# Last mixture's routed experts of a four-layer decoder: rows stationary in the first product, bias by a picked table row, rows loaded six tiles ahead, and another order of the first loads

## The chip, the cores and the metric

The kernel runs on one core of one Trainium2 chip. The metric is the device time of one execution, in microseconds, given as the median of the runs. Engines are named PE (TensorE, with PEld its weight load), ACT (ScalarE), DVE (VectorE), POOL (GpSimd) and SP (SyncE, which here only issues DMAs).

## What is computed

A decoder of 8 sequences of 100 tokens, width 256, with four layers of self attention, cross attention and a feed-forward part, twelve stages in all, each followed by `x = layernorm(x + stage(x))`. The change is in the last stage, a mixture of experts, and in the first loads of the program. The last stage is, cut to what matters (E_R = 8 routed experts, H = 1024 hidden units, K = 2 experts per token, C = 256):

```python
def _L3_ffn_ref(u, g_shared, W1_s, b1_s, W2_s, b2_s, g_routed, W1_r, b1_r, W2_r, b2_r, centroids):
    def _experts_mlp(x, g, W1, b1, W2, b2):
        xn = _rmsnorm(x, g)
        h = jnp.einsum('btc,ech->bteh', xn, W1) + b1
        h = jax.nn.gelu(h, approximate=False)
        return jnp.einsum('bteh,ehc->btec', h, W2) + b2
    h_s = _experts_mlp(u, g_shared, W1_s, b1_s, W2_s, b2_s).sum(axis=-2)
    scores = jax.nn.sigmoid(u @ centroids)
    gpk, i_topk = jax.lax.top_k(scores, K)
    gk = gpk / scores.sum(axis=-1, keepdims=True)
    routed_all = _experts_mlp(u, g_routed, W1_r, b1_r, W2_r, b2_r)
    routed_topk = jnp.take_along_axis(routed_all, i_topk[..., None], axis=2)
    h_r = (gk[..., None] * routed_topk).sum(axis=-2)
    return u + h_s + h_r
```

## The kernel before

**The stages.** `program` loads the inputs, and then runs the twelve stages one after the other; each stage is a block of engine programs that is written out by hand, and the order of the work on an engine is the order of its code. Nothing reorders it. Between blocks all engines meet.

**The first loads.** SP issues five DMAs in a row (L4143 to L4147): `XT` (the tokens, features on partitions), the weights of stage 0 (`pack0`), `tables_sb`, `X` (the tokens, tokens on partitions) and `ctxT` (the context, 2888 KB). It then waits until `XT`, `tables_sb` and `X` are there. With that the block ends, and only then do the engines begin stage 0.

**The last stage.** `l3_ffn` first picks for each token two of the eight experts and gives each (token, expert) pair a row in a list that is sorted by expert (`Routes.vector_route`). POOL scatters the 1600 rows to DRAM (`l3f_rows`). The list is cut into 20 tiles of 128 rows; every tile belongs to one expert (its `owner`). While the shared experts run (`experts`), none of this is waited for. Then comes `routed_experts`, and after it `routed_tail`, which gathers two result rows per token, weighs them, adds them and normalises.

**`routed_experts`.** A tile is done in two units, one for each half of the hidden units: 20 tiles, 40 units `u`, tile `i = u // 2`. A unit's weights (1026 KB: W1 and W2 of 512 hidden units, and the bias) come by one DMA on SP's queue into one of four buffers (`landing`, two of them in the `ctxT` tensor, two named `l3f_expert`). All operands of TensorE are split into two numbers of reduced width, high and low, and each product is made of three: high with low, high with high, low with high. So per unit:

- DVE makes `w_high` of W1 (L3086), then `w_low` of W1 (L3088). ACT makes `w_high` of W2 (L3063), and POOL `w_low` of W2 (L3120). Each of these is 128 x 1024 numbers. `w_high` and `w_low` have two buffers.
- In every second unit PE turns the next tile's rows `x_rows` (L3012, two transposes), ACT makes `x_high` of them (L3058), DVE `x_low` (L3094).
- `first(u)`: for each of four groups of 128 hidden units six matmuls (L3024 to L3026), **weights stationary and 128 rows moving**. The result has hidden units on partitions, so ACT can add the bias in the Gelu itself (L3073, four instructions of 128 x 128).
- ACT makes `h_high` (L3077), DVE `h_low` (L3111), each 128 x 512.
- `second(u - 1)`: twelve matmuls (L3038 to L3040) with the hidden units stationary and 256 columns of W2 moving. After both units of a tile DVE copies the result (L3101), and SP stores it (L3000).

PE runs `first(u)` and then `second(u - 1)`. SP, in step `u`, waits for the split of W1, the split of W2 and the four Gelus of unit `u` (the bias lies in the buffer), loads unit `u + 4` (L2941), in even steps stores a tile, and in odd steps loads the rows of tile `i + 2` (L2986) into one of two buffers. These rows are turned in PE's step `2i + 3`, so the load has one unit of work between its issue and its use.

**`routed_tail`.** POOL issues 16 gathers (L3141), and only then the eight steps of `rstd_pool` (L135, L137). DVE adds the shares of sequence j (L3182), takes its statistics, and normalises sequence j - 2 (L122), which needs `rstd` of that one.

## Time and profile before

| | us |
|---|---|
| median of 3 runs | 2613.74 (2607.96 to 2623.17) |
| the profiled execution | 2616.16 |
| its span, first to last instruction | 2614.3 |
| stages 0 to 10 (0 to 2249) | 2249 |
| last stage, gate and shared experts (2249 to 2353) | 104 |
| routed experts (2353 to 2576) | 223 |
| tail (2576 to 2614.3) | 38.3 |

Over the span PE is busy 83%, PEld 64%, DVE 59%, ACT 43% and POOL 22%. These shares are averages over twelve stages with different limits. What the change can do is decided in the last two lines of the table and in the first 15 us. A time is read as start and duration in microseconds from the span's start. "PEclk" is the clock that was granted to TensorE, as a share of 2.4 GHz; only 1.00 and 0.50 occur within a short stretch, and anything between is a mixture. Matmul durations are modelled and overlap, so the cost of one is read from the distance between two starts.

### The profile page before, as it was taken

How to read it: one execution, taken by the hardware profiler on the slowest of the kernel's cores; microseconds unless marked ns; L12 is line 12 of the kernel's file. 1: busy time of each engine (PE TensorE's matmuls, PEld its weight loads, DVE VectorE, ACT ScalarE, POOL GpSimd, SP SyncE). 2: the span in 40 equal slices, each digit the busy share in tenths (PEclk: the TensorE clock that was granted, in tenths of full speed). 3: DMA queues.
4: the chain of work that ended last, by engine and by line, in shares of the span. 5: the costliest groups of instructions: out<-in, count | busy, mean ns of one | idle time of the engine just before them, and what ended most of it. 6: DMA issues, size and time to landing. Idle time of an engine off the chain costs nothing. (4 is left out here: it accounts for less than half of the span.)

```text
span 2614.3 us, 42273 instructions
## 1 busy us (share of the span) xinstructions
PE 2166.2 (83%) x14834; PEld 1685.9 (64%) x14834; DVE 1535.2 (59%) x3631; ACT 1121.6 (43%) x3143; POOL 586.0 (22%) x725
## 2 busy tenths in 40 slices
PE   5799674668999976869978868989996999798893
PEld 3566441226777754559956538879995566598883
DVE  4566648996556553556555554545554556556865
ACT  5566344452444433533311444523332366455652
POOL 0200017992000010010022420000003222213555
PEclk9899787899999986669977979979997899697987
DMA  3000012210000003314310014322210000245762
GB/s 110 9 2 2 33 67 76 64 63 33 1 1 1 1 31 115 111 62 165 116 41 0 5 31 122 92 95 92 92 43 35 5 8 4 92 155 174 228 212 87
DMA packets 58247, 174.92 MB, mean 67 GB/s; under 512 B 18327, under 2 KB 28155, under 8 KB 56008
## 3 DMA queue, kind: packets, MB, share of 16 engines
q1 hardware_dynamic: 56012, 169.23, 20.1%
q0 software_dynamic: 2048, 3.29, 0.4%
q8 instruction: 107, 1.75, 0.3%
q14 instruction: 80, 0.66, 0.1%
HBM read 154.11 MB, written 18.38 MB: 66 GB/s over the span
## 5 line engine op out<-in xcount | busy, mean ns | idle before, releaser
L2410 PE MATMUL ps<-l1a_zc,tables_sb 128*128 128x400 f32 x256 | 108.8, 558 | 95.2 <-POOL l1a_zc L2339 60.3
L2410 PEld LDWEIGHTS ps<-l1a_zc,tables_sb 128*128 128x128 f32 x256 | 47.3, 202 | 156.6 <-POOL l1a_zc L2339 88.3
L1912 ACT ACTIVATE l1x_probs<-ps,l1x_nmax 100x361 f32<-100x361 f32 x128 | 70.7, 558 | 164.5 <-DVE l1x_nmax L1987 164.5
L2350 POOL TENSOR_TENSOR l1a_dbx<-l1a_dx,l1a_rows 128x400 f32<-128x400 f32 x128 | 130.5, 1059 | 7.0 <-DMA l1a_rows<-l1a_rows_spilled 4.9
L2363 ACT ACTIVATE ps<-l1a_delta,weights 128x400 f32<-128x400 f32 x128 | 76.5, 598 | 81.1 <-DVE ps L2393 53.1
L1026 ACT ACTIVATE l3x_probs<-l3x_s_sb,l3x_nmax 100x361 f32<-100x361 f32 x128 | 75.3, 589 | 70.4 <-DVE l3x_nmax L1115 66.4
L1024 ACT ACTIVATE l0x_probs<-ps,l0x_nmax 100x361 f32<-100x361 f32 x128 | 70.7, 557 | 65.0 <-DVE l0x_nmax L1122 56.8
L3024 PE MATMUL ps<-l3f_routed_x_high,l3f_routed_w_low 128*128 128x128 f32 x320 | 95.5, 298 | 3.5 <-DVE l3f_routed_w_low L3088 1.7
L3025 PE MATMUL ps<-l3f_routed_x_high,l3f_routed_w_high 128*128 128x128 f32 x320 | 95.3, 298 | 0.0
L3026 PE MATMUL ps<-l3f_routed_x_low,l3f_routed_w_high 128*128 128x128 f32 x320 | 95.2, 298 | 0.0
L2602 PE MATMUL ps<-l2f_x_high,l2f_w_high 128*128 128x400 f32 x272 | 95.0, 349 | 0.0
L2603 PE MATMUL ps<-l2f_x_low,l2f_w_high 128*128 128x400 f32 x272 | 94.3, 347 | 0.0
L2601 PE MATMUL ps<-l2f_x_high,l2f_w_low 128*128 128x400 f32 x272 | 94.3, 347 | 0.0
L2393 DVE TENSOR_TENSOR_SCAN ps<-ps,l1a_dbx 128x400 f32<-128x400 f32 x86 | 84.6, 994 | 16.6 <-POOL l1a_dbx L2350 9.8
L1115 DVE CUSTOM_DVE_ANT_0 l3x_s_sb<-ps,l3x_mask_b 100x361 f32<-100x361 f32 x128 | 63.2, 531 | 46.6 <-PE ps L931 46.3
L3120 POOL TENSOR_TENSOR l3f_routed_w_low<-ctxT,l3f_routed_w_high 128x1024 fp32r<-128x1024 f32 x20 | 53.6, 2680 | 121.5 <-ACT l3f_routed_w_high L3063 121.5
L1399 PE MATMUL ps<-l2x_a_kept,l2x_a_taps 100*100 100x100 f32 x768 | 75.9, 258 | 2.9 <-DMA l2x_a_taps<-l2x_taps_spread 2.6
L2758 DVE SCALAR_TENSOR_TENSOR l2f_hg<-ps,l2f_biases,l2f_act_out 128x800 f32<-128x800 f32 x34 | 35.7, 1051 | 72.4 <-PE ps L2603 72.4
L1399 PEld LDWEIGHTS ps<-l2x_a_kept,l2x_a_taps 100*100 100x100 f32 x768 | 74.3, 174 | 5.5 <-DMA l2x_a_taps<-l2x_taps_spread 3.3
L1122 DVE TENSOR_REDUCE l0x_nmax<-ps 100x2 f32<-100x722 f32 x64 | 58.2, 909 | 32.3 <-PE ps L931 32.3
L1987 DVE TENSOR_REDUCE l1x_nmax<-ps 100x2 f32<-100x722 f32 x64 | 58.0, 906 | 29.2 <-PE ps L1842 29.1
L135 POOL TENSOR_SCALAR l1x_heads_all_vareps<-l1x_heads_all_meanvar 100x1 f32<-100x1 f32 x8 | 1.7, 217 | 324.5 <-DVE l1x_heads_all_meanvar L115 324.5
(714 smaller groups left out, 6754.5 us busy)
## 6 DMA issues: line engine op xcount, KB each, us to landing
ctxT<-l_ffn_units SPq DMA_DIRECT2D x20, 1026.0 KB, 5.7
l3f_expert<-l_ffn_units SPq DMA_DIRECT2D x20, 1026.0 KB, 5.5
l2x_a_taps<-l2x_taps_spread SPq DMA_DIRECT2D x8, 1912.5 KB
l2f_landing<-l_ffn_units SPq DMA_DIRECT2D x17, 771.0 KB, 6.0
l1a_rows<-l1a_rows_spilled SPq DMA_DIRECT2D x32, 400.0 KB, 3.5
l1f_gates<-l1f_gates SPq DMA_DIRECT2D x16, 800.0 KB, 4.1
l1f_positions<-l1f_staged SPq DMA_DIRECT2D x16, 621.9 KB
l1f_landing<-l_ffn_units SPq DMA_DIRECT2D x16, 512.0 KB, 3.5
```

The lines of the kernel that those rows point to most:

```text
L1026: last = act.activation(probs[:, n % 2, r, 0:KEYS], s_sb[:, h % 3, r % 2, :], ACT.Exp, scale=-1.0, bias=nmax[:, n % 2, r:r + 1], accum_out ...
L1399: last = pe.matmul(score_bank(r)[:, n, :], taps[:, j % 2, first:first + S], kept[:, g % 3, n, c:c + S], start=(c == 0), stop=(c == 2))
L2350: pool.tensor_tensor(dbx[:, n % BUFS, :], dx[:, j, m, :], rows[:, g % RING, 0, :], ALU.mult).then_inc(s.dbx_ready, 1)
L2363: act.activation(da(n), delta_h[:, m, j, :], ACT.Exp, scale=a_log[:, m, i:i + 1]).then_inc(s.da_ready, 1)
L2393: dve.tensor_tensor_scan(z(n), da(n), dbx[:, n % BUFS, :], 0.0, ALU.mult, ALU.add).then_inc(s.scan_done, 1)
L2410: pe.matmul(y_bank(m), st.ident, zc[:, n % DONE, :], start=(i == 0), stop=(i == NS - 1)).then_inc(s.sum_done, 1)
L2601: pe.matmul(out, r(w_lo), r(x_hi), start=start, stop=False)
L2602: pe.matmul(out, r(w_hi), r(x_hi), start=False, stop=False)
L2603: return pe.matmul(out, r(w_hi), r(x_lo), start=False, stop=stop)
L3024: pe.matmul(out, r(lo), r(x_high[i % 2][:, k, :]), start=(k == 0), stop=False)
L3025: pe.matmul(out, r(hi), r(x_high[i % 2][:, k, :]), start=False, stop=False)
L3026: last = pe.matmul(out, r(hi), r(x_low[i % 2][:, k, :]), start=False, stop=(k == KT - 1))
```

## The change

**Routed experts.** The first product is turned round: the rows (`x_high`, `x_low`) are stationary and 512 columns of W1 move, so a unit needs six matmuls with 512 columns instead of 24 with 128. The result now has rows on partitions. So the bias can't be added in the Gelu: a seventh matmul adds it, whose stationary operand `pick` (64 x 128, made by POOL once per tile) has ones in the two rows of the owner, and whose moving operand is a table `bias_parts` of the eight experts' biases, high parts in partitions 0 to 31 and low parts in 32 to 63. Gelu is one instruction of 128 x 512. Four PE transposes per unit (`turn_hidden`) bring the hidden units back onto partitions, and `h_high` and `h_low` are made from PSUM. ACT now makes `w_high` of W1 too, which DVE did. The pipeline is one step deeper: PE's step is `first(u)`, `turn_hidden(u - 1)`, `second(u - 2)`. SP no longer waits for the Gelu, and the rows have six buffers (in `XT`, which is free by then). The pack of stage 11 grows by the bias table and a column `who`; two small DVE instructions in the routing make `mine` from it.

**Tail.** The `rstd_pool` of sequence j - 3 stands behind the gathers of sequence j.

**First loads.** `pack0` is issued before `XT`; only `XT` and `tables_sb` are waited for at the block's end; `X` has a semaphore of its own on which DVE alone waits; `ctxT` is issued behind the block.

The core of the diff:

```diff
-            h_bank = lambda u, j: st.ps[:, 6 * (u % 2) + j // 2, j % 2 * P:(j % 2 + 1) * P]
+            h_bank = lambda u: st.ps[:, u % 2, 0:512]
+            turned_bank = lambda u: st.ps[:, 6 + u % 2, 0:J * P].rearrange("p (j t) -> p j t", j=J)
...
                 def load_rows(i):
-                    after(sp, s.x_turned, i - 1)
-                    sp.dma_start(x_rows[i % 2][:], routes.rows[i * P:(i + 1) * P, :]).then_inc(rows_loaded[i % 2], 16)
+                    after(sp, s.x_turned, i - ROW_SLOTS + 1)
+                    sp.dma_start(x_rows[:, i % ROW_SLOTS, :], routes.rows[i * P:(i + 1) * P, :]).then_inc(rows_loaded[i % ROW_SLOTS], 16)
...
                         sp.wait_ge(s.w1_split, u + 1)
                         sp.wait_ge(s.w2_split, u + 1)
-                        sp.wait_ge(s.gelu_done, 4 * (u + 1))
+                        if geglu:
+                            sp.wait_ge(s.h_split, u + 1)
                         routes.sync_load(sp, u + R)
...
-                    after(pe, s.gelu_done, 4 * (u - 1))
-                    for j in range(4):
-                        out = h_bank(u, j)
-                        for k in range(KT):
-                            lo, hi = w1(w_low, u, j // 2, k, j % 2), w1(w_high, u, j // 2, k, j % 2)
-                            pe.matmul(out, r(lo), r(x_high[i % 2][:, k, :]), start=(k == 0), stop=False)
-                            pe.matmul(out, r(hi), r(x_high[i % 2][:, k, :]), start=False, stop=False)
-                            last = pe.matmul(out, r(hi), r(x_low[i % 2][:, k, :]), start=False, stop=(k == KT - 1))
-                        if j % 2 == 1:
-                            last.then_inc(s.h_ready, 1)
+                    pe.wait_ge(s.pick_ready, i + 1)
+                    after(pe, s.hidden_done, u - 1)
+                    pe.matmul(h_bank(u), r(pick[i % 2][:]), r(bias_parts[:, h * 512:(h + 1) * 512]), start=True, stop=False)
+                    for k in range(KT):
+                        hi, lo = r(x_high[i % 2][:, k, :]), r(x_low[i % 2][:, k, :])
+                        pe.matmul(h_bank(u), hi, r(w1(w_low, u, k)), start=False, stop=False)
+                        pe.matmul(h_bank(u), hi, r(w1(w_high, u, k)), start=False, stop=False)
+                        last = pe.matmul(h_bank(u), lo, r(w1(w_high, u, k)), start=False, stop=(k == KT - 1))
+                    last.then_inc(s.h_ready, 1)
+
+                def turn_hidden(u):
+                    pe.wait_ge(s.hidden_done, u + 1)
+                    after(pe, s.h_split, u - 1)
+                    for j in range(J):
+                        last = pe.transpose(turned_bank(u)[:, j, :], hidden[u % 2][:, j, :], st.ident)
+                    last.then_inc(s.h_turned, 1)
...
-                for u in range(U):
-                    if u % 2 == 1 and u // 2 + 1 < N:
-                        turn_rows(u // 2 + 1)
-                    first(u)
-                    if u:
-                        second(u - 1)
-                second(U - 1)
+                for u in range(U + 2):
+                    if u < U:
+                        if turns_at(u) is not None:
+                            turn_rows(turns_at(u))
+                        first(u)
+                    if 1 <= u <= U:
+                        turn_hidden(u - 1)
+                    if u >= 2:
+                        second(u - 2)
...
+                for u in range(U + 2):
                     if u + 1 < U:
-                        cut_second(u + 1)
+                        cut_first(u + 1)
+                    if u < U:
+                        if turns_at(u) is not None:
+                            cut_rows(turns_at(u))
+                        raise_hidden(u)
+                    if 1 <= u <= U:
+                        cut_hidden(u - 1)
+                    if u < U:
+                        cut_second(u)
...
-                copy_results(N - 1)
+                for u in range(U + 3):
                     if u + 1 < U:
                         split_first(u + 1)
...
+                    if u >= 3 and (u - 3) % H == H - 1:
+                        copy_results((u - 3) // H)
...
+                    if 1 <= u <= U:
+                        split_hidden(u - 1)
...
-                for j in range(B):
-                    rstd_pool(pool, wide, s, j)
+                for j in range(B + GATHER_LAG):
+                    if j < B:
+                        for k in range(K):
+                            pool.indirect_dma_start(got[:, j, k, :], None, routes.results,
+                                                    bass.IndirectOffsetOnAxis(routes.row[:, j, k:k + 1], 0)).then_inc(gathered[j], 16)
+                    if j >= GATHER_LAG:
+                        rstd_pool(pool, wide, s, j - GATHER_LAG)
...
+                sp.dma_start(packs[stages[0]], dram[f"pack{stages[0]}"]).then_inc(pack_loaded[stages[0]], 16)
                 sp.dma_start(st.XT[:], dram["x_features"]).then_inc(start_loaded, 16)
-                sp.dma_start(packs[stages[0]], dram[f"pack{stages[0]}"]).then_inc(pack_loaded[stages[0]], 16)
                 sp.dma_start(st.tables[:], dram["tables"]).then_inc(start_loaded, 16)
-                sp.dma_start(st.X[:], dram["x_tokens"]).then_inc(start_loaded, 16)
-                sp.dma_start(st.ctxT[:], dram["ctx_features"]).then_inc(ctx_loaded, 16)
-                sp.wait_ge(start_loaded, 48)
+                sp.dma_start(st.X[:], dram["x_tokens"]).then_inc(x_loaded, 16)
+                sp.wait_ge(start_loaded, 32)
```

**ACT, in the middle of the routed experts.** Names are tiles (`w_high` the high part of a unit's weights, `x_high` of the rows, `hidden` the Gelu's result, `ps` PSUM); "waits" lists semaphores, `routing4` and `routing5` those of the weight loads. Before:

```order
1721 L3063 ACTIVATE l3f_routed_w_high0<-ctxT 128x2x512 [waits set13,routing4]
1722 L3073 ACTIVATE l3f_routed_hidden0<-ps,ctxT 128x128 [waits set9,set12]
1723 L3073 ACTIVATE l3f_routed_hidden0<-ps,ctxT 128x128 [waits set9] x3
1724 L3077 ACTIVATE l3f_routed_h_high0<-l3f_routed_hidden0 128x512 [waits set13,set10]
1725 L3063 ACTIVATE l3f_routed_w_high1<-ctxT 128x2x512 [waits set13,routing5]
1726 L3058 ACTIVATE l3f_routed_x_high1<-ps,weights1 128x128 [waits set9,set2]
1727 L3058 ACTIVATE l3f_routed_x_high1<-ps,weights1 128x128
```

Now:

```order
1717 L3102 ACTIVATE l3f_routed_w_high0<-l3f_expert2 128x2x512 [waits set22]
1718 L3098 ACTIVATE l3f_routed_w_high0<-ctxT 128x2x512 [waits set16,routing4]
1719 L3093 ACTIVATE l3f_routed_x_high0<-ps,weights1 128x128 [waits set16,set6]
1720 L3093 ACTIVATE l3f_routed_x_high0<-ps,weights1 128x128
1721 L3111 ACTIVATE l3f_routed_hidden1<-ps 128x512 [waits set19,set16]
1722 L3120 ACTIVATE l3f_routed_h_high0<-ps 128x512 [waits set22,set19]
1723 L3102 ACTIVATE l3f_routed_w_high1<-l3f_expert3 128x2x512 [waits set22]
1724 L3098 ACTIVATE l3f_routed_w_high1<-ctxT 128x2x512 [waits set16,routing5]
```

Per unit ACT now has two cuts of weights (L3102 for W2, which waits for `second(u - 2)`, and straight behind it L3098 for W1 of the unit after next), one Gelu and one cut of the hidden units.

**DVE, at the same place.** Before:

```order
3003 L3101 COPY l3f_routed_y_rows0<-ps 128x256 [waits set13]
3004 L3086 CAST l3f_routed_w_high0<-ctxT 128x2x512 [waits set9,routing4]
3005 L3088 TENSOR_TENSOR l3f_routed_w_low0<-ctxT,l3f_routed_w_high0 128x2x512 [waits set5]
3006 L3094 SCALAR_TENSOR_TENSOR l3f_routed_x_low0<-ps,weights1,l3f_routed_x_high0 128x128 [waits set3]
3007 L3094 SCALAR_TENSOR_TENSOR l3f_routed_x_low0<-ps,weights1,l3f_routed_x_high0 128x128
3008 L3111 TENSOR_TENSOR l3f_routed_h_low1<-l3f_routed_hidden1,l3f_routed_h_high1 128x512 [waits set11]
```

Now:

```order
3002 L3150 SCALAR_TENSOR_TENSOR l3f_routed_x_low0<-ps,weights1,l3f_routed_x_high0 128x128 [waits set7]
3003 L3150 SCALAR_TENSOR_TENSOR l3f_routed_x_low0<-ps,weights1,l3f_routed_x_high0 128x128
3004 L3169 TENSOR_TENSOR l3f_routed_h_low0<-ps,l3f_routed_h_high0 128x512 [waits set20]
3005 L3141 TENSOR_TENSOR l3f_routed_w_low1<-ctxT,l3f_routed_w_high1 128x2x512 [waits set9]
3006 L3174 COPY l3f_routed_y_rows0<-ps 128x256 [waits set22]
3007 L3169 TENSOR_TENSOR l3f_routed_h_low1<-ps,l3f_routed_h_high1 128x512 [waits set20]
```

The cast of W1 is gone from DVE, the wait for the weights' DMA with it, and the result's copy (L3174) stands behind the split of W1 (L3141) of the unit that is three ahead of the tile's last one.

**SP, the first instructions of the program.** Before:

```order
1 L4143 DMA XT<-x_features 128x1600
2 L4144 DMA weights<-pack 128x2048
3 L4145 DMA tables_sb<-tables 128x342
4 L4146 DMA X<-x_tokens 100x2048
5 L4147 DMA ctxT<-ctx_features 128x5776
6 L4140 UNCONDITIONAL_BRANCH
7 L4157 DMA weights<-pack 128x2564
```

Now:

```order
1 L4233 DMA weights<-pack 128x2048
2 L4234 DMA XT<-x_features 128x1600
3 L4235 DMA tables_sb<-tables 128x342
4 L4236 DMA X<-x_tokens 100x2048
5 L4230 UNCONDITIONAL_BRANCH
6 L4245 DMA ctxT<-ctx_features 128x5776
7 L4248 DMA weights<-pack 128x2564
```

The branch is the end of the block, at which SP waits; `ctxT` has moved behind it.

## Rows read from the trace of the kernel before

**Rows 1.** Page, part 4: the chain that ended last, by line.
```profile
DMA l3f_routed_x_rows<-l3f_rows 3%; PE ps L3026 1%; PE ps L3025 1%; PE ps L3024 1%; POOL l3f_got L3141 1%; PE ps L3038 0%; PE ps L3012 0%; PE ps L3040 0%; PE ps L3039 0%; POOL l3f_routed_w_low L3120 0%; DVE l3f_routed_w_low L3088 0%; SPq L2941 0%; ACT l3f_routed_hidden L3073 0%; DVE l3f_tail_all_resid L3182 0%; DVE l3f_tail_all_stats L113 0%
```
**Rows 2.** The chain in order of time, two tiles: start us, us, what.
```profile
2456.91 5.88 DMA l3f_routed_x_rows<-l3f_rows
...
2467.22 5.84 DMA l3f_routed_x_rows<-l3f_rows
```
**Rows 3.** Waits, 2353 to 2578: engine line waited for, total us, times, longest.
```profile
PE ps L3012 <- DMA l3f_routed_x_rows<-l3f_rows: 22.9, 15, 4.9
```
**Rows 4.** Windows: length, busy us, PEclk, DMA share, GB/s.
```profile
2353.00:2576.00 223.00, 197.94 (x1480) 193.28 (x1480) 160.40 (x180) 129.18 (x280) 108.38 (x40) 0.88 0.61 194
```
**Rows 5.** Timeline of PE, full clock: start us, us, engine, line, operation.
```profile
2341.75 0.35 PE L2601 MATMUL ps<-l3f_x_high,l3f_w_low 128*128 128x400 f32 x1
2341.93 0.34 PE L2602 MATMUL ps<-l3f_x_high,l3f_w_high 128*128 128x400 f32 x1
...
2396.25 0.44 PE L3012 MATMUL ps<-tables_sb,l3f_routed_x_rows 128*128 128x128 f32 x2 [1.78 <-DMA l3f_routed_x_rows<-l3f_rows]
...
2463.02 0.30 PE L3024 MATMUL ps<-l3f_routed_x_high,l3f_routed_w_low 128*128 128x128 f32 x1
...
2465.73 0.33 PE L3038 MATMUL ps<-l3f_routed_w_low,l3f_routed_h_high 128*128 128x256 f32 x1
...
2467.09 0.28 PE L3040 MATMUL ps<-l3f_routed_w_high,l3f_routed_h_low 128*128 128x256 f32 x1
```
**Rows 6.** Timeline of PE: two neighbouring matmuls at half clock.
```profile
2400.38 0.41 PE L3039 MATMUL ps<-l3f_routed_w_high,l3f_routed_h_high 128*128 128x256 f32 x1
2400.59 0.41 PE L3040 MATMUL ps<-l3f_routed_w_high,l3f_routed_h_low 128*128 128x256 f32 x1
```
**Rows 7.** Groups of ACT, 2455 to 2521: busy us, mean ns, idle before.
```profile
L3077 ACT ACTIVATE l3f_routed_h_high<-l3f_routed_hidden 128x512 fp32r<-128x512 f32 x13 | 8.2, 632 | 0.4
L3063 ACT ACTIVATE l3f_routed_w_high<-l3f_expert 128x1024 fp32r<-128x1024 f32 x7 | 7.4, 1061 | 1.7 <-PE ps L3040 1.7
L3058 ACT ACTIVATE l3f_routed_x_high<-ps,weights 128x128 fp32r<-128x128 f32 x12 | 3.8, 364 | 3.9 <-PE ps L3012 3.9
```
**Rows 8.** Timeline of POOL and DVE: POOL began first here.
```profile
2463.44 2.32 POOL L3120 TENSOR_TENSOR l3f_routed_w_low<-l3f_expert,l3f_routed_w_high 128x1024 fp32r<-128x1024 f32 x1 [2.43 <-ACT l3f_routed_w_high L3063]
...
2463.75 3.09 DVE L3088 TENSOR_TENSOR l3f_routed_w_low<-ctxT,l3f_routed_w_high 128x1024 fp32r<-128x1024 f32 x1
```
**Rows 9.** The same, near 2541: DVE began first here.
```profile
2541.45 1.22 DVE L3088 TENSOR_TENSOR l3f_routed_w_low<-l3f_expert,l3f_routed_w_high 128x1024 fp32r<-128x1024 f32 x1
2542.59 0.60 DVE L3094 SCALAR_TENSOR_TENSOR l3f_routed_x_low<-ps,weights,l3f_routed_x_high 128x128 fp32r<-128x128 f32 x2
...
2541.59 3.13 POOL L3120 TENSOR_TENSOR l3f_routed_w_low<-ctxT,l3f_routed_w_high 128x1024 fp32r<-128x1024 f32 x1 [5.50 <-ACT l3f_routed_w_high L3063]
```
**Rows 10.** Landing of the weight loads, a result store, and DVE's result copy.
```profile
DMA to landing us min/median/max: 5.3/5.6/6.2
...
2483.36 0.47 SPq L3000 DMA_DIRECT2D l3f_results<-l3f_routed_y_rows  x1
...
L3101 DVE COPY l3f_routed_y_rows<-ps 128x256 f32<-128x256 f32 x6 | 2.5, 412 | 0.0
```
**Rows 11.** Tail: last gather, DVE's wait, last shares; gathers, us to landing.
```profile
2598.70 1.01 POOL L3141 DMA_INDIRECT l3f_got<-l3f_results,l3f_row  x1 [0.30 <-issue]
...
2600.73 0.41 DVE L122 TENSOR_SCALAR X<-l3f_tail_all_resid,l3f_tail_all_meanvar,l3f_tail_all_rstd 100x256 f32<-100x256 f32 x1 [10.49 <-POOL l3f_tail_all_rstd L137]
...
2608.63 1.00 DVE L3182 SCALAR_TENSOR_TENSOR l3f_tail_all_resid<-l3f_got,l3f_share,l3f_tail_all_resid 100x256 f32<-100x256 f32 x2
...
l3f_got<-l3f_results,l3f_row POOLq DMA_INDIRECT x16, 2.9
```
**Rows 12.** Start: SP behind its wait; what the queue had moved by 8 us.
```profile
14.69 0.34 SPq L4157 DMA_DIRECT2D weights<-pack  x1
...
q1 hardware_dynamic: 463, 2.39, 83.1%
```

217 lines of the change are left out of this document (136 added, 81 removed).

## The prediction, made before the changed kernel was run

> **What bounds the kernel now.** I read the chain that ended last first. Its largest line is no engine at all: it is the load of `x_rows` [rows 1]. In order of time the chain takes such a load once in every tile of the routed experts, and two neighbouring ones start 10.31 us apart (2467.22 less 2456.91) [rows 2]. That is the period of a tile at full clock, 20 tiles. The waits say the same from PE's side: before the turning of the rows it stood idle 22.9 us in 15 tiles [rows 3]. Then the windows: the routed stretch takes 223 us with a mean granted clock of 0.88; as only 1.00 and 0.50 occur, TensorE ran at half speed for 2 x 0.12 x 223 = 54 us of it [rows 4]. One fall is close behind such an idle gap: PE stood idle 1.78 us before 2396.25 [rows 5], and at 2400.4 two matmuls stand 0.21 us apart [rows 6], where 256 columns take 0.12 at full clock ((2467.09 - 2465.73) / 11, first start to last start) [rows 5]. So three things are to be gained there: the wait for rows, the 24 short matmuls per unit, and perhaps some of the slow clock. Outside this stretch the change touches only the tail and the first loads; stages 0 to 10 are the same code, and I give them no change.
>
> **PE per unit.** Now: `first` takes 2.71 us (2463.02 to 2465.73), `second` 12 x 0.12 = 1.4 [rows 5]. New: seven matmuls with 512 columns. The trace has 400 columns at 0.18 us distance [rows 5]; in proportion 512 would be 0.23, and 128 columns cost 0.11 each, so no less than that. I take 0.23, 7 x 0.23 = 1.6 us. Four transposes: 0.44 for two with the modelled end is an upper bound of 0.22 each [rows 5], 0.11 as for any 128 columns the lower; I take 0.1, since the same rows as a plain 128-column step is nearest: 0.4 to 0.5 us. With the rows' turning (0.1 per unit) PE needs 1.6 + 0.4 + 1.4 + 0.1 = 3.5 to 3.7 us instead of 4.3. This saves little by itself; it is not the new period.
>
> **ACT per unit.** Two cuts of 1024 columns at 1.06, two instructions of 512 at 0.63, half of two row cuts at 0.36 [rows 7]: 2.12 + 1.26 + 0.36 = 3.7 us. A Gelu of 512 numbers from PSUM has no row; the copy of 512 (0.63) and the cut of 1024 (1.06) are its bounds, and I take 0.63, the same number of elements. Durations overlap a little at their ends, so 3.5 to 3.8. ACT is not the bound either.
>
> **DVE and POOL.** POOL's subtract of 1024 takes 2.32 us when it starts first, and DVE's, begun 0.3 later, then takes 3.09 and ends 1.08 behind POOL's end [rows 8]. When DVE starts first it takes 1.22, and POOL's takes 3.13 [rows 9]. The two exclude each other. DVE's instruction that reads PSUM and one operand in SBUF took its 0.60 for two beside POOL [rows 9]. In the new order ACT's cut of W2 releases POOL, and the cut of W1 that follows 1.06 later releases DVE, so POOL always starts first and DVE's split of W1 ends about 0.1 + 2.3 + 1.1 = 3.5 us after the cut of W2. `h_low` now reads PSUM, so it should no longer be held up. The Trainium skill (SBUF — State Buffer, Who interferes with whom) says that a VectorE instruction with two SBUF inputs contends with a GpSimd instruction that reads SBUF, and that one with at most one SBUF input does not. By that rule, the trace agrees (3.09 against 0.60).
>
> **The new loop through the engines.** Call E(u) the end of ACT's cut of W2 of unit u. From there: DVE's split of W1 of unit u + 2 at +3.5, signal 0.1, `first(u + 2)` 1.6, turn 0.4, `second(u)` 1.4, end of the pipeline and signal 0.25, cut of W2 1.06: E(u + 2) = E(u) + 8.3. That is one tile, 8.3 us.
>
> **The new loop through SP.** The bound of the rows is gone: six tiles ahead is over 40 us for a load of 6 us. The next wait on this queue is that of the weights. In even steps SP loads unit 2i + 4, then waits for the result copy of tile i - 1, and only behind this store does it load unit 2i + 5. The copy now stands one step later, behind the split of W1 of unit 2i + 3, so at E(2i + 1) + 3.5 + 0.41 [rows 10]. The store's issue takes 0.47, landing of the weights 5.6 (5.3 to 6.2) [rows 10]. So unit 2i + 5 is there at E + 10.0, while ACT would cut it at E + 8.3, right behind E(2i + 3). ACT waits s = 10.0 - x, where x is the tile's period; the cut (1.06), signal (0.1) and DVE's split (1.22, POOL is done by then) end at s + 2.4 behind E(2i + 3) instead of 3.5, the rest of the loop is 4.8. So x = s + 2.4 + 4.8 = 17.2 - x, x = 8.6 us. With 6.2 us to landing it is 8.9, with 5.3 8.45. The traffic per tile (2 x 1026 KB and two times 128 KB) is the same in 8.6 instead of 10.3 us, and DMA share would go from 0.61 to about 0.8, so I lean to the long end: **8.8 us per tile, 4.4 per unit**.
>
> **Sum for the routed stretch.** Start to the first matmul 4.8 as before (the rows' load, the turn, the cuts; the bias table is cut while that load runs). 39 periods of 4.4: 171.6. The last `first` and the deeper drain: 1.6 + turn 0.4 + `second` 1.4 + cut, split and last `second` 3.7 = 7.1. Slow clock: at half speed PE alone needs 7 x 0.43 + 12 x 0.21 + 5 x 0.2 = 6.5 us per unit, 13 per tile, against 8.8. The first spell (PE comes cold from the wait at 2353) costs 13 us x (1 - 8.8 / 13) = 4 to 5, and I allow one more spell, since the 1.8 to 2 us gaps are gone: 9. In all 4.8 + 171.6 + 7.1 + 9 = 192.5, against 223: **-30.5**.
>
> **Tail.** DVE stood 10.49 us before L122, because `rstd` of sequence 0 came behind the last gather [rows 11], and five sequences' shares queued behind that wait. Now DVE keeps pace, but five `rstd` steps stand ahead of the last gather. One takes 0.9 to 1.0 (from the end of the last gather, 2599.7, to L122 at 2600.73), so it starts 4.7 us later, at 2603.4 on the old clock. Its data land 2.9 us after that [rows 11], 2606.3; before, the last shares began at 2608.63 and the span ended 5.7 later. So 2606.3 + 5.7 = 2612.0, and a gather may be held up in between: **-2.2 to -2.9**, I take -2.5.
>
> **First loads.** SP came out of the wait at 14.69 [rows 12]. By 8.0 us the queue had moved 2.39 MB, and `XT`, `pack0` and `tables_sb` are 2.04 MB [rows 12]. If the loads finish roughly in order, only `X` (slowed by `ctxT`) was open from 8 us on. Upper bound of the gain 6.7, lower bound 0 (if `tables_sb` was the last one); I take **-5.5**. `X` is needed by DVE only when the first products are there. `ctxT` starts some 5 us later and is needed in stage 1, far behind. **Routing**: two small DVE instructions, **+0.3** at most. The larger pack of stage 11 loads during stage 10, free.
>
> Total: -30.5 - 2.5 - 5.5 + 0.3 = -38.2. The profiled execution took 2616.2 (span 2614.3 and 1.9 around it), so it would be 2578; the median shown is 2.4 below that execution, so I predict **2575.5**.
>
> **Rivals.**
> 1. *The weight loads become slow.* If overlapping loads take 7 us instead of 5.6, x = (4.4 + 7 + 7.2) / 2 = 9.3 us per tile, 10 us more: 2585. For it: loads would be issued in pairs 2 to 3 us apart. Against it: share 0.61 leaves room. It widens the range.
> 2. *The clock falls more often.* PE now waits some 0.8 us in every 4.4 us instead of 1.8 us in 10.3. If half the time were slow, 39 units take 39 / (0.5 / 4.4 + 0.5 / 6.5) = 205, the stretch 217 and the whole 2600. If it is slow throughout: 39 x 6.5 + 12 = 265, +42 in the stretch, 2648. It decides at two thirds of the time at half clock (equal to before), and at four fifths the kernel is slower by over 0.5%. For it: the clock of the stretch is unsteady already (0.88). Against it: with PE at half speed PE has work without a gap, and after such stretches the clock came back in the trace. This is the case on the other side. The Trainium skill (TensorE: Matmul & The Clock Gate, A second HAM failure mode: psum-queue depth-cycling) says that frequent short idles between groups of matmuls can make the clock swing; the trace neither shows nor excludes it for gaps under 1 us.
> 3. *The loops have more slack than I think* and PE or ACT bound at 3.7 us: 39 x 3.7 = 144, 27 less: 2548.
> 4. *The rows were only where the wait showed*, and the period stays near 10 us for a cause that I don't see: 39 x 5.0 + 21 = 216, 2599.
>
> **Chances.** Forecast with its own range 2560 to 2592: 0.62. Rival 1 beyond that (to 2600): 0.11. Rival 2: 0.07 for half to four fifths slow (2600 to 2625), 0.05 for more. Rival 3: 0.08. Rival 4: 0.07. The range that should hold 8 in 10 is 2555 to 2602. A measurement of this kernel tells 0.5% (13 us) from no change. Faster by more than that (under 2600.7): 0.62 + 0.11 + 0.08 + most of rival 4 = 0.86; same 0.09; slower 0.05.
>
> **What would show it.** In the profile after: no wait of PE for `x_rows` beyond the first; two starts of L3049 in neighbouring tiles 8.4 to 9.2 us apart at full clock, and seven matmuls with 512 columns in 1.6 us; DVE's L3141 at about 2.2 to 3.1 us when behind POOL; ACT waiting for a weights DMA in odd units only; SP's odd loads 2 us behind the split of W2; the last gather at about +24 us in the tail; SP past its first wait at 8 to 9.5 us. The forecast is wrong if the mean clock of the stretch is under 0.8, if PE's L3049 waits for a DMA in every unit, or if stages 0 to 10 move by more than a few us.

## The result and the profile after

The changed kernel takes 2696.8 us (median; 2694.4 to 2701.9 in 4 runs), the kernel before 2618.5 beside it (2608.0 to 2625.7, 4 runs). The ratio is 1.031, 95% interval 1.026 to 1.035: slower, where the prediction had said 2575.5 with a range to 2602.

The profiled execution after has a span of 2699.8 us, against 2614.3. A sum in three pieces shows where the 85.5 us are:

| piece | before | after | difference |
|---|---|---|---|
| start to the first load of rows for the routed experts | 2353.1 | 2355.4 | +2.3 |
| from there to the end of the last copy of results | 223.2 | 308.3 | +85.1 |
| from there to the end | 38.0 | 36.1 | -1.9 |

So it is the routed experts alone. The windows of the profile after (length, busy us with counts of PE, PEld, DVE, ACT, POOL, granted clock, DMA share, GB/s) answer to [rows 4]:

```profile
2355.00:2664.00 309.00, 209.71 (x960) 168.27 (x960) 136.91 (x142) 134.89 (x201) 111.22 (x60) 0.77 0.44 140
```

PE's busy time grew by only 12 of the 85 us (209.7 against 197.9), DMA share fell from 0.61 to 0.44, the clock from 0.88 to 0.77. Something makes everybody wait. PE's waits between 2355 and 2665 name it (us in total, times, longest):

```profile
PE ps L3046 <- POOL l3f_routed_pick L3198: 92.5, 19, 5.4
PE ps L3037 <- DVE l3f_routed_bias_parts L3177: 5.0, 1, 5.0
PE ps L3069 <- POOL l3f_routed_w_low L3200: 1.5, 1, 1.5
PE ps L3046 <- DVE l3f_routed_w_low L3141: 1.4, 1, 1.4
```

The wait for rows [rows 3] is gone, as forecast. In its place stands a wait of 4.9 us in each tile but the first: the bias matmul (L3046) waits for `pick`, the table row that POOL copies for the tile. Why it is late, the timeline over all engines shows near 2521 (start us, us, engine, line, operation, idle before it and what ended that):

```profile
2518.62 2.37 DVE L3141 TENSOR_TENSOR l3f_routed_w_low<-l3f_expert,l3f_routed_w_high 128x1024 fp32r<-128x1024 f32 x1 [3.16 <-ACT l3f_routed_w_high L3098]
...
2520.67 1.06 ACT L3102 ACTIVATE l3f_routed_w_high<-ctxT 128x1024 fp32r<-128x1024 f32 x1 [0.60 <-PE ps L3071]
...
2521.80 2.17 POOL L3200 TENSOR_TENSOR l3f_routed_w_low<-ctxT,l3f_routed_w_high 128x1024 fp32r<-128x1024 f32 x1 [1.89 <-ACT l3f_routed_w_high L3102]
2522.71 2.35 DVE L3141 TENSOR_TENSOR l3f_routed_w_low<-l3f_expert,l3f_routed_w_high 128x1024 fp32r<-128x1024 f32 x1 [0.59 <-ACT l3f_routed_w_high L3098]
2523.93 1.28 POOL L3198 CAST l3f_routed_pick<-l3f_mine 64x128 fp32r<-64x128 f32 x1
...
2525.47 0.76 PE L3046 MATMUL ps<-l3f_routed_bias_parts,l3f_routed_pick 64*128 64x512 f32 x1 [4.83 <-POOL l3f_routed_pick L3198]
2526.16 0.79 PE L3049 MATMUL ps<-l3f_routed_w_low,l3f_routed_x_high 128*128 128x512 f32 x1
2526.75 0.63 PE L3050 MATMUL ps<-l3f_routed_w_high,l3f_routed_x_high 128*128 128x512 f32 x1
2527.18 0.63 PE L3051 MATMUL ps<-l3f_routed_w_high,l3f_routed_x_low 128*128 128x512 f32 x1
```

W1 of the even unit (the first DVE row) was ready at 2521.0. But POOL writes `pick(i)` only when it comes to unit 2i, so behind its split of W2 of unit 2i - 1. That split waits for ACT's cut of W2 (L3102), and the cut waits for PE's `second(2i - 3)`, the last thing PE does before it wants `pick(i)`. Thus the work of two units that were meant to overlap stands in a row once per tile. The chain that ended last is this loop (start us, us, what); its next round is 14.88 us later:

```profile
2520.67 1.07 ACT l3f_routed_w_high L3102
2521.74 0.07 issue
2521.80 2.17 POOL l3f_routed_w_low L3200
2523.98 1.24 POOL l3f_routed_pick L3198
2525.22 0.24 issue
2525.47 0.76 PE ps L3046
...
2535.55 1.07 ACT l3f_routed_w_high L3102
```

Two details in the timeline. `pick` takes 1.28 us, although the first one, which ran alone, took 0.28:

```profile
2355.58 0.28 POOL L3198 CAST l3f_routed_pick<-l3f_mine 64x128 fp32r<-64x128 f32 x1 [55.45 <-POOLq L2557]
```

DVE's split of W1 had been waiting since 2522.71 for POOL to be done (the exclusion of [rows 8]); when POOL's split ended at 2523.97, DVE came first, and the copy came behind it (2525.06 to 2525.21). And PE, back from 4.83 us of idling, runs at half clock: L3050 and L3051 stand 0.43 us apart, where they stood 0.23 apart at 2518.15 to 2518.38, before the gap. The mean distance of two neighbouring result stores stands for the period of a tile, (2658.6 - 2387.2) / 18 = **15.08 us**; before it was (2570.6 - 2376.2) / 18 = 10.80:

```profile
L3027 SPq DMA_DIRECT2D l3f_results<-l3f_routed_y_rows x19: 343/344/348, 2387.2 to 2658.6; - x19
```

I use this measure (18 distances of 19 stores) for all kernels below. It has a flaw in the new order: when the last of these stores comes, TensorE has no first product left to do, so the 18th distance is short (10.3 us here, 9.7 in filler, 4.1 to 4.5 in the others). It makes the mean some 0.3 us too small (0.8 in rows_two), in the new kernels alone. Against the forecast, and against the kernel before, the 17 full distances count. Their mean and their median, a tile as it mostly was, read from the same stores:

| kernel | mean of 18 | mean of full ones | median of full ones |
|---|---|---|---|
| before | 10.80 | 10.80 | 10.1 |
| rows_six | 9.74 | 9.74 | 9.64 |
| changed | 15.08 | 15.36 | 15.61 |
| filler | 13.41 | 13.62 | 14.22 |
| rows_two | 17.23 | 18.00 | 17.96 |
| pick_early | 8.94 | 9.20 | 9.01 |
| no_pick | 8.82 | 9.09 | 9.00 |
| store_late | 9.03 | 9.30 | 9.00 |
| rows_first | 8.85 | 9.13 | 8.69 |
| rows_first_np | 8.94 | 9.22 | 9.05 |

Each line is one trace. Where mean and median part, a few tiles were long, often at a lower granted clock.

### The profile page after: what moved, and what is told of

Read it like the earlier page. It is cut to its first block and busy times, and to the rows that moved or that the text cites. A ratio compares the mean times of both kernels' runs of the same rounds, so it can differ in the third digit from the quotient of the medians.

```text
span 2699.8 us, 41176 instructions
## 1 busy us (share of the span) xinstructions
PE 2185.7 (81%) x14314; PEld 1665.9 (62%) x14314; DVE 1512.4 (56%) x3594; ACT 1128.3 (42%) x3064; POOL 591.2 (22%) x745
## 5 line engine op out<-in xcount | busy, mean ns | idle before, releaser
L3046 PE MATMUL ps<-l3f_routed_bias_parts,l3f_routed_pick 64*128 64x512 f32 x40 | 25.5, 637 | 93.9 <-POOL l3f_routed_pick L3198 92.5
L3169 DVE TENSOR_TENSOR l3f_routed_h_low<-ps,l3f_routed_h_high 128x512 fp32r<-128x512 f32 x40 | 27.3, 684 | 103.3 <-ACT l3f_routed_h_high L3120 103.3
L3111 ACT ACTIVATE l3f_routed_hidden<-ps 128x512 f32<-128x512 f32 x40 | 23.9, 597 | 127.2 <-PE ps L3051 127.2
L2727 ACT ACTIVATE l2f_hg_high<-l2f_hg 128x800 fp32r<-128x800 f32 x34 | 29.7, 873 | 100.9 <-DVE l2f_hg L2761 100.9
```

## The experiments

**Theory Q**: `pick` in POOL's queue is the cause, and the rest of the prediction holds. **Theory C**: the clock alone keeps the new shape slow. **Theory S**: the new shape itself costs more than summed. Ratios are to the kernel before, run beside each (medians 2615.9 to 2617.0 us).

### The picked row one step earlier (pick_early)

```
 for u in range(U):
     i = u // H
-    if u % H == 0:
-        after(pool, s.h_ready, H * (i - 1))
-        pool.tensor_copy(r(pick[i % 2][:]), routes.mine[:, i:i + 1]...
+    if u == 0 or (u % H == H - 1 and i + 1 < N):
+        n = 0 if u == 0 else i + 1
+        after(pool, s.h_ready, H * (n - 1))
+        pool.tensor_copy(r(pick[n % 2][:]), routes.mine[:, n:n + 1]...
```

> The changed kernel, but POOL makes the picked row of tile i+1 one step earlier, ahead of the split of W2 of the odd unit of tile i, not behind it. Theory Q (queue): the time was lost because the picked row of each tile stood behind POOL's split of W2, so that the first product of every even unit waited 4.8 us. Then PE's wait for the picked row is gone, the clock of the stretch comes back to 0.85 or more, the stretch from the first rows load to the last copy of results takes 190 to 205 us instead of 309, and the whole 2575 to 2592. Theory C (clock): PE pauses in every unit anyway and stays at half clock for more than half of the stretch: clock under 0.8, stretch 240 to 265, the whole 2630 to 2655. Theory S (shape): the seven matmuls with 512 columns or the turning of the hidden rows cost more than I summed: no wait for the picked row, clock fine, but the tile at 10 us or more, the whole 2600 or more.

Measured: 2580.1 us (2576.4 to 2587.8), ratio 0.986, interval 0.983 to 0.989. PE's waits in the stretch, and its window:

```profile
PE ps L3046 <- DVE l3f_routed_x_low L3150: 17.5, 18, 1.8
PE ps L3037 <- DVE l3f_routed_bias_parts L3177: 4.9, 1, 4.9
PE ps L3046 <- DVE l3f_routed_w_low L3141: 4.9, 6, 1.6
...
2353.00:2550.00 197.00, 167.29 (x962) 135.38 (x960) 117.82 (x143) 133.80 (x201) 110.59 (x60) 0.96 0.66 219
```

The wait for `pick` is gone, the clock is 0.96, first load of rows to last copy takes 2549.7 - 2355.5 = 194.2 us, a tile (2544.7 - 2383.8) / 18 = 8.94, or 9.2 by the full ones. One instruction a few lines further up is worth 4.3% of the kernel. Q stands; C (0.80 or less) and S (10 us per tile) fall. What sets the period now is the loop through SyncE, in the chain of waits:

```profile
2438.68 5.60 DMA l3f_expert<-l_ffn_units
2444.28 0.02 issue
2444.30 1.07 ACT l3f_routed_w_high L3098
2445.38 0.02 issue
2445.40 0.04 DVE l3f_routed_w_low L3141
2445.44 1.11 issue
2446.54 0.42 DVE l3f_routed_y_rows L3174
2446.97 0.02 issue
2446.99 0.35 SPq L3027
...
2447.61 6.24 DMA ctxT<-l_ffn_units
```

2447.61 less 2438.68 is 8.93 us: weights land, cut and split of W1, copy of results, store, next odd load. (The 1.11 "issue" is the rest of DVE's 1.22.) The copy of tile i stands behind the split of W1 of unit 2i + 5, four units behind the tile's last one and not three, as the section on the change has it; that is the unit whose weights the load before brought. So this loop closes without TensorE.

### No copy of the row at all (no_pick)

```
-pe.wait_ge(s.pick_ready, i + 1)
-pe.matmul(h_bank(u), r(pick[i % 2][:]), r(bias_parts[...
+pe.matmul(h_bank(u), r(routes.mine[:, i:i + 1].to_broadcast([64, P])), r(bias_parts[...
```

> The changed kernel without the copy of the picked row: the bias matmul takes its stationary side straight from the table of owners, one column of 64 partitions repeated 128 times. Theory Q: POOL does only its split of W2 as before the change, PE's wait of 4.8 us per tile is gone, the same 2575 to 2592 as with the early pick. If the early pick still holds POOL or the access that DVE and POOL share for its 1.24 us on the path, this kernel is up to 19 x 1.24 = 24 us faster than the early pick; if it lies in POOL's free time, within 3 us. Theory C: 2630 or more here too. A repeated column as the stationary side has no row yet: if loading it is slow, L3046 and what follows it would be 0.2 us or more longer than the other matmuls of its group.

(The copy is gone from POOL's code as well, and `mine` is written in the number format of the matmul.)

Measured: 2577.9 us (2574.0 to 2585.6), ratio 0.986 (0.983 to 0.989), 8.82 us per tile. The mean is 0.12 us per tile less than with the early copy, but most tiles take 9.0 in both. So the early copy costs nothing that these traces could tell: it is done while POOL would be idle. The repeated column as the stationary side costs nothing either; the matmul takes 498 ns on average in both kernels. Not the copy was dear, but its place.

### The pause filled with matmuls (filler)

```
+if h == 0 and i >= 1:
+    for _ in range(24):
+        pe.matmul(st.ps[:, 4 + i % 2, 256:512], r(pick[(i - 1) % 2][:]), r(bias_parts[:, 0:256]), ...)
 pe.wait_ge(s.pick_ready, i + 1)
```

> The changed kernel, with the pick where it is, but TensorE runs 24 matmuls of 256 columns, whose result nobody reads, in every even unit before it waits for the picked row. It splits the loss into the wait itself and the clock. They take 24 x 0.12 = 2.9 us at full clock and 5.0 at half, and fill most of the 4.8 us. Theory QC (the wait and, behind it, the half clock that the pause brings): with the pause filled the granted clock of the stretch is 0.95 or more instead of 0.77, a tile takes 8.2 + 3.9 = 12.1 us, 12 to 13, the stretch 245 to 265, the whole 2635 to 2655. Theory Q alone (the wait is all of it, the slow matmuls lie in its shadow): 15.1 us per tile as before, 2697 within 8. If the extra matmuls only lengthen TensorE's work: over 2705.

Measured: 2661.2 us (2 runs), ratio 1.016 (1.012 to 1.021), (2620.8 - 2379.5) / 18 = 13.41 us per tile, clock 0.92. PE did the 24 matmuls and then waited 0.5 us at most for the same `pick`:

```profile
PE ps L3049 <- POOL l3f_routed_pick L3201: 9.4, 18, 0.5
...
2355.00:2627.00 272.00, 238.40 (x1411) 200.80 (x1410) 133.00 (x136) 130.28 (x196) 111.48 (x59) 0.92 0.48 156
```

With 24 x 19 matmuls more, the kernel is 36 us faster than the changed one. So of the 15.08 - 8.94 = 6.1 us that a tile lost, 1.7 came back by the clock alone. This is a lower bound of what the half clock behind the pause costs, since it was not gone: tiles alternate between 12.7 and 14.2 us, and in the long one of 2515.8 to 2530.1 the clock from 2516 to 2518 was 0.53. The windows of the changed kernel and of pick_early give the rest. For the same matmuls PE was busy 209.7 us and 167.3, and idle 99.3 and 29.7. Of 112 us lost, 42 are slower work and 70 are waiting, so I estimate 2.3 us of the 6.1 for the clock and 3.8 for the wait itself. The changed kernel's chain says nearly the same: its even `first` takes 3.61 us (2525.47 to 2529.08), its odd one at full clock 2.02 (2531.63 to 2533.65), and the four transposes behind them 0.85 and 0.44, together 2.0 more. I had expected 12 to 13 us per tile, a clock of 0.95 and 2635 to 2655 for the whole, and missed all three; my sum there took `first` at 1.6 us and left out the split of the rows, see below.

### Rows six ahead alone, in the old kernel (rows_six)

```
-x_rows = [sb(f"x_rows{i}", [P, D]) for i in range(2)]
+x_six = st.XT[:].rearrange("p k b t -> p (k b t)")[:, 0:6 * D]...
...
-if h == 1 and i + 2 < N:
-    load_rows(i + 2)
+if h == 1 and i + 6 < N:
+    load_rows(i + 6)
```

> The kernel before with one edit: the rows of a tile are loaded six tiles ahead, not two. The prediction's first step says that the wait for the rows sets the period of 10.31 us. If so, the wait (22.9 us in 15 tiles) goes and nothing takes its place at once: the stretch falls from 223 to 200 to 208, the whole by 12 to 22 us, ratio 0.992 to 0.995. Rival (the wait stood in parallel to another of the same length, as the weights' loads behind the result's store): the wait shows up elsewhere, the period stays at 10 us or more, the whole within 5 us of before.

Measured: 2599.0 us (2598.5 to 2603.4, 7 runs), ratio 0.994 (0.992 to 0.996); 9.74 us per tile instead of 10.80. PE's waits in its stretch:

```profile
PE ps L3025 <- DVE l3f_routed_w_low L3089: 14.0, 15, 1.3
PE ps L3013 <- DMA XT<-l3f_rows: 4.9, 1, 4.9
```

The load of rows did bound the old kernel; without it 14 us of waits for DVE's split of W1 come up, and the gain is 18 us, about half of what all parts together bring. The first step of the prediction holds, but most of the gain is not the wait itself. The usual tile went from 10.1 to 9.64 us only, some 8 us in 18 tiles; the next limit stood close behind. The other 11 lie mostly in three tiles of the trace of before, of 15.2, 12.7 and 16.7 us at granted clocks of 0.57, 0.73 and 0.51. The traces of loads_only and tail_only, which load the rows as before, have three tiles of 12.8 to 14.6 each; with rows six ahead none takes more than 10.7. That the waits for rows bring these slow spells is what the four traces suggest; no run separates the two.

### Rows two ahead, in the new order (rows_two)

```
-ROW_SLOTS = 6
+ROW_SLOTS = 2
```

(made on the kernel with the early pick)

> The changed kernel with the early pick, but with the rows loaded two tiles ahead, as before the change. Theory R (rows six ahead are needed for the new pace): the rows of tile i + 2 are issued behind POOL's split of the odd unit of tile i and the store, 4.9 us after its W2 is cut, and land 5.5 later, while TensorE wants them 3.6 after that cut; the loop closes over 10.4 + the turn, 1.6, 0.4, 1.4 and 1.3, so a tile takes 15 us, the whole near 2700. Rival: the load is issued earlier than I think (it doesn't wait for the store), 2.8 + 5.5 + 5 = 13.3 us, the whole near 2665. If rows don't matter any more: 2580.

Measured: 2734.9 us (2 runs), ratio 1.044 (1.040 to 1.049); (2690.1 - 2380.0) / 18 = 17.23 us per tile.

```profile
PE ps L3037 <- DMA XT<-l3f_rows: 131.3, 18, 7.8
...
2355.00:2700.00 345.00, 205.50 (x970) 160.85 (x968) 136.82 (x144) 134.44 (x196) 112.82 (x61) 0.78 0.37 125
```

A wait of 7.3 us in every tile, against 6.8 in the sum. The sum also had every matmul at full clock; here the clock was 0.78, and PE was busy 38 us longer than in pick_early for the same matmuls, 2.0 us per tile. Together this gives 17.5 where 15 was expected; a full tile took 18.0, and the last 0.5 stays open. In the new order the cut of W2 waits for `second` of two units before, and SyncE issues the rows only behind the split that follows this cut; the new order needs rows loaded further ahead than two tiles.

### The store behind the odd load (store_late)

```
-if u % H == 0 and done >= 0:
+if u % H == H - 1 and done >= 0:
     sp.wait_ge(s.y_copied, done + 1)
     sp.dma_start(routes.results[...
```

(on no_pick)

> The version without the copy of the picked row, with one more edit: SyncE issues the store of a finished tile's results in its odd steps, behind the load of the odd unit's weights, not in its even steps ahead of it. In the kernel with the early pick the chain of waits runs through this queue: weights landing 5.6 us, cut of W1 1.07, split 1.11, copy of results 0.42, store issue 0.34, next load, in all 8.94 us per tile. Theory SP (this loop sets the period, as the prediction said with 8.8): ACT no longer waits for weights (24 to 28 us before), the next limit is the loop through ACT's cut of W2, POOL, DVE and PE, which I summed at 8.3 us; 19 x 0.6 = 12 us less: 2562 to 2570. Rival (shared): the loads then overlap and take as much longer as they start earlier, landing at 7 us or more, no gain, within 3 us of 2578.

Measured: 2581.1 us (2570.9 to 2588.1), ratio 0.986 (0.982 to 0.989); (2533.0 - 2370.5) / 18 = 9.03 us per tile. ACT's wait for weights fell to a few us, and the loads still land in 5.7 us, but nothing was gained. DVE's rows tell why, first without this edit (no_pick), then with it:

```profile
2440.15 2.38 DVE L3140 TENSOR_TENSOR l3f_routed_w_low<-l3f_expert,l3f_routed_w_high 128x1024 fp32r<-128x1024 f32 x1 [1.21 <-ACT l3f_routed_w_high L3097]
...
2445.78 1.23 DVE L3140 TENSOR_TENSOR l3f_routed_w_low<-l3f_expert,l3f_routed_w_high 128x1024 fp32r<-128x1024 f32 x1 [2.13 <-ACT l3f_routed_w_high L3097]
```

```profile
2442.27 2.38 DVE L3140 TENSOR_TENSOR l3f_routed_w_low<-ctxT,l3f_routed_w_high 128x1024 fp32r<-128x1024 f32 x1 [0.59 <-ACT l3f_routed_w_high L3097]
...
2447.18 2.38 DVE L3140 TENSOR_TENSOR l3f_routed_w_low<-l3f_expert,l3f_routed_w_high 128x1024 fp32r<-128x1024 f32 x1 [1.60 <-ACT l3f_routed_w_high L3097]
2449.48 0.60 DVE L3149 SCALAR_TENSOR_TENSOR l3f_routed_x_low<-ps,weights,l3f_routed_x_high 128x128 fp32r<-128x128 f32 x2
```

When ACT has to wait for the odd unit's weights, its cut of W1 comes so late that POOL is done and DVE splits alone in 1.23 us. When the weights are there, DVE's split is always behind POOL's and takes 2.38. The loop of the engines, which I had put at 8.3 us, is 9.0. From the end of the cut of W2 at 2446.20 in this trace: POOL from 2446.27 to 2448.47, DVE 1.1 behind it to 2449.56. The split of the rows follows, since the first product waits for it too, and PE starts at 2450.18, 0.6 behind. Then, read one tile earlier, `first` takes 1.90 from its first start to the turn (2441.18 to 2443.08), not 1.6; the turn 0.35, 0.2 until the second matmul of `second`, 1.3 for the rest of it (to 2444.94), 0.2 and the cut of 1.06. The sum is 9.0, and 13 of the 17 full tiles of this trace took 8.9 to 9.0. The expectation of 2562 to 2570 was wrong by these 0.7 us per tile. The rival's number (no gain) came true, its mechanism (landing at 7 us or more) did not.

### The split of the rows ahead of W1's (rows_first, rows_first_np)

```
 for u in range(U + 3):
+    if u < U and turns_at(u) is not None:
+        split_rows(turns_at(u))
     if u + 1 < U:
         split_first(u + 1)
-    if u < U and turns_at(u) is not None:
-        split_rows(turns_at(u))
```

> The version with no pick and the late store, and in VectorE's order the split of the rows stands ahead of the split of W1, not behind it. With the late store no load is waited for, and a tile takes 9.03 us: split of W1 held behind POOL, then the split of the rows (0.6), then the first product. Theory E (the engines' loop sets the period): the rows' split fits in while POOL holds the access, so 0.5 us go per tile: 8.4 to 8.6, 19 x 0.5 = 10 us in the routed stretch against the late store. Rival: VectorE's split of the rows waits itself for ACT's cut of the rows and pushes the split of W1 back, nothing gained or 0.3 us per tile lost. In the whole time stages 0 to 10 wander by several us, so the distance of the result stores decides.

> The same order of VectorE, but with the store in its old place, so the version with no pick and this one edit. There a tile takes 8.82 us, and the loop runs through SyncE in the even steps (copy of results, store, next load). The edit does not touch that loop's step behind the split of the odd unit. Theory SP (this loop alone sets the period): 8.8 us per tile as before the edit. Theory E (both loops share the tile): 8.3 to 8.6.

Measured: 2578.4 us (2572.7 to 2581.3) with the late store, (2532.1 - 2372.8) / 18 = 8.85 per tile; 2577.9 (2574.5 to 2581.2) with the store in its old place, (2535.1 - 2374.2) / 18 = 8.94. The ratios are 0.984 (0.981 to 0.988) and 0.984 (0.981 to 0.987). In rows_first the mean gain per tile is 0.18, not 0.5. Its timeline shows that DVE then splits W1 in 1.22 in the odd step, but weights are late again in places:

```profile
2446.96 0.61 DVE L3149 SCALAR_TENSOR_TENSOR l3f_routed_x_low<-ps,weights,l3f_routed_x_high 128x128 fp32r<-128x128 f32 x2 [3.58 <-ACT l3f_routed_x_high L3092]
2447.49 1.22 DVE L3140 TENSOR_TENSOR l3f_routed_w_low<-l3f_expert,l3f_routed_w_high 128x1024 fp32r<-128x1024 f32 x1
...
2445.36 1.06 ACT L3097 ACTIVATE l3f_routed_w_high<-l3f_expert 128x1024 fp32r<-128x1024 f32 x1 [1.82 <-DMA l3f_expert<-l_ffn_units]
```

For rows_first_np theory SP was right (8.8 expected, 8.94 measured): its period is that loop's. For rows_first the mean missed theory E, but the single distances bear out half of it: nine of the 17 full tiles took 8.38 to 8.69 us, as E says, where in store_late none took less than 8.9. The mean is made by the others, of 8.8 to 11.9 us: in some the weights were late at full clock (9.45 from 2415.8), in some the granted clock was low as well (0.79 and 0.89 from 2442.7 to 2464.6, 0.83 from 2473.1). So the two loops lie close together, and what frees one meets the other. Whether a fifth landing slot would free both wasn't tried.

### The first loads alone (loads_only)

```
-sp.wait_ge(start_loaded, 48)
+sp.wait_ge(start_loaded, 32)
...
+if n == 0:
+    nc.sync.dma_start(st.ctxT[:], dram["ctx_features"]).then_inc(ctx_loaded, 16)
```

(with the pack ahead of `XT`, as in the change)

> The kernel before with one edit: the new order and waits of the first loads. In the changed kernel TensorE began 6.0 us earlier but stage 11 began 2 us later, and between 35 and 45 us it ran at a granted clock of 0.50 where the kernel before ran at 0.89 and 1.00. Theory G (given back): the earlier start brings this slow spell each time: TensorE first at 9.1 us, a half-clock spell within the first 60 us, stage 1 at 115 to 116 us as before, the whole within 3 us of before. Theory L (luck): the spell is not tied to the start; stage 1 begins 5 to 6 us earlier, the whole 4 to 6 us faster, ratio 0.998.

Measured: 2613.0 us against 2616.9, ratio 0.997 (0.995 to 1.000), 12 runs against 18. The middle of the interval is 7 us, its ends 1 and 14: a gain, which does not tell 3 from 6 us. Both theories had put too much into one trace. The same stage 0, with the same order of loads, shows this between 30 and 40 us, first in the changed kernel, then in pick_early:

```profile
30.00:40.00 10.00, 8.31 (x89) 5.93 (x88) 4.16 (x35) 7.38 (x36) 0.40 (x1) 0.67 0.01 2
```

```profile
30.00:40.00 10.00, 7.51 (x93) 4.80 (x92) 4.94 (x37) 7.38 (x36) 0.40 (x1) 0.93 0.01 2
```

The trace of rows_six, with the old loads, has 0.55 in this window, and that of filler, with the new ones, 0.94. So the slow spell comes and goes with the execution, whatever the order of the loads. A marker behind stages 0 to 10, the clearing of `l3f_rows` at the start of stage 11, stood at 2253.0 in the trace of before, and in the kernels with the old loads at 2258.1 and 2260.8. With the new loads it stood at 2243.2, 2246.1, 2246.8, 2247.1, 2247.6, 2252.9, 2255.1, 2255.2 and 2255.3. These are 12 us of scatter among kernels with the same stages 0 to 10 and the same loads; the means differ by 7.4 us. With three traces on one side that does not contradict the forecast of 5.5, and shows it no better than the interval does. The +2.3 of the table above lies within the scatter.

### The tail alone (tail_only)

```
-for j in range(B):
+for j in range(B + 3):
...
+    if j >= 3:
+        rstd_pool(pool, wide, s, j - 3)
```

> The kernel before with one edit: POOL's order in the tail, three gathers ahead and then a reciprocal root behind every gather. From the last copy of results to the end it takes 38.4 us before and 36.5 in the changed kernel. Theory: the edit alone does this, 36.3 to 36.7, VectorE's wait of 10.49 us is gone, and the last gather starts 24 to 25 us behind the first. Rival: the 2 us come from the routed experts' last steps, and this kernel shows 38 to 38.5. The whole time can't tell 2 us.

Measured: ratio 1.001 (0.998 to 1.004), which can't tell 2 us, as foreseen. In the trace the last copy begins at 2578.5 and the span ends at 2614.9: 36.4 us, against 38.4 before and 36.5 in the changed kernel. DVE's wait of 10.49 us [rows 11] is gone; its largest share in the tail is now

```profile
DVE X L122 <- POOL l3f_tail_all_rstd L137: 5.2, 5, 1.2
```

and the order of POOL alone does it.

## Why the prediction was wrong

**The step that failed is "PE per unit" with "the new loop through the engines".** They priced the bias matmul as one of seven matmuls with 512 columns, and followed the loop from the cut of W2 to DVE's split of W1. `pick`, which that matmul reads, was never given a place. It is a new operation on POOL, queued behind a split that waits for ACT, which waits for PE; the added wait on PE has this whole chain behind it. The lines stood in the diff, and the order of POOL's instructions shows `pick` of a tile directly behind the split of the odd unit before. The check that was due, for each added wait the queue of the engine that ends it, was made for SyncE and for DVE, not for POOL. It cost 6.1 us in 19 tiles, some 117 us; the rest of the routed sum is measured by pick_early.

**With that one instruction moved, the sum held.** Routed stretch: 192.5 forecast, 194.2 in pick_early. Period: 8.8 forecast, 9.0 in most tiles and 9.2 on average, and by the loop that was named. From the first `first` to the last one (2360.2 to 2540.2) it took 180.0 us; the forecast had 171.6 for the 39 units and 9 for slow clock, 180.6. At 4.5 us per unit the 39 take 175.5, so slow spells and late weights cost 4.5 and not 9. The end took 9.5 us (2540.2 to 2549.7) and not 7.1. ACT waited for weights in every other unit (23.5 us in all), also as said. Whole: 2575.5 forecast, 2580.1 (2576.4 to 2587.8). Two of its premises were shown too: the rows' load was the bound before (rows_six), and the new order needs rows more than two tiles ahead (rows_two).

**The good period was partly luck.** The engines' loop is 9.0 us and not 8.3: `first` takes 1.9 us, since the first two matmuls of a group stand 0.40 and 0.34 apart and not 0.23, and the split of the rows (0.6) was left out of the loop. This is why the late store brought nothing. It did not spoil the 8.8, because the loop through SyncE is as long by itself. The prediction did not see that: it made x out of both loops, 17.2 - x, and so got 8.6. It put the copy of results behind a split of W1 that ends 3.5 us behind the cut of W2, where its own next step has that split end at s + 2.4. With s + 2.4 in both places s falls out, and x = 2.4 + 0.41 + 0.47 + 5.6 = 8.9 us, without the engines' loop. The step from 8.6 to 8.8 was taken for slower loads at a DMA share of 0.8; the share was 0.80 (2383.8 to 2427.3 in pick_early), but the loads were no slower (5.4 us there).

**Smaller terms.** Landing: 5.6 us forecast, median 5.6 in pick_early; rival 1 did not occur, with the loads more often in flight. DVE's split behind POOL's: 2.38 measured, in the forecast 2.2 to 3.1. `h_low` reads PSUM and is no longer held up: 0.68 us for 512 columns. This is what the Trainium skill (SBUF — State Buffer, Who interferes with whom), cited in the prediction, says of a VectorE instruction with at most one input in SBUF, and the trace agrees. That POOL's small copy, which reads SBUF, comes under the same exclusion as its split (1.28 us behind DVE's split, 0.28 alone) was the part that I did not apply. Tail: -2.5 forecast, -1.9 measured. First loads: SyncE past its wait at 8.69 instead of 14.69 us, -6.0 against -5.5.

**The rivals.** The case on the other side was to be a falling clock in gaps under 1 us. The clock did fall (0.77), but behind gaps of 4.8 us, and as a follower: it is at least 1.7 of the 6.1 us, by the busy times 2.3. With gaps of about 1 us before some 24 of the 40 units (22.4 us in all, pick_early) it stayed at 0.96, so the rival as written did not come true. The sentence on what would make the forecast wrong named "mean clock of the stretch under 0.8"; that happened, for a cause that the list did not have. It also said "if stages 0 to 10 move by more than a few us"; they move by 12 us between executions of the same code, and as a test it was worth nothing.

## What to carry to other kernels

For every semaphore wait that a change adds, write down what stands ahead of the signalling instruction in its own engine's queue, and what that in turn waits for; a 0.3 us copy behind a split that depends on the waiting engine cost 92.5 us of waits. Small operands for a tile belong ahead of the long work of the tile before, or out of the queues altogether. When two loops have nearly the same length, freeing one gives nothing: price both before moving a transfer, and measure a stretch by its own period, since the whole span wanders. Look at the single periods too: a mean hides a short last one and a few at half clock.

## What the runs showed of the hardware

- A POOL copy of 64 x 128 numbers takes 0.28 us alone and 1.28 when DVE's two-operand split of 1024 columns, which began to wait 1.2 us earlier, stands ready at the moment at which POOL is free: DVE goes first.
- One matmul with a repeated column (64 partitions, repeated 128 times) as the stationary side took 498 ns, the same as with a real 64 x 128 tile.
- The first two matmuls of 512 columns of a group start 0.40 and 0.34 us apart at full clock, the following 0.23; it is nearly the same where PE had no pause before the group (0.42 and 0.33 from 2445.25 in store_late). The first of them is the bias matmul with 64 partitions.
- 456 matmuls (24 in 19 tiles), whose result nobody reads, made the kernel 36 us faster: the granted clock of the stretch was 0.92 instead of 0.77.
- The same stages in the same code end up to 12 us apart between executions; the clock between 30 and 40 us was granted at 0.67 in one and 0.93 in another.
- In each of three traces with the rows loaded two tiles ahead in the old order, three tiles of the routed experts took 12.7 to 16.7 us, where the median was 9.9 to 10.1; in the trace of before they had granted clocks of 0.51 to 0.73.
